# Finer interleaving of the second projection in two mixture-of-experts layers, a longer filler, and earlier work on the Pool engine

## Chip, cores and metric

The kernel runs on one core of a Trainium2 chip, in one launch. The metric is the device time of one execution in microseconds (us). The engines are PE (TensorE; PEld is its weight load), DVE (VectorE), ACT (ScalarE), POOL (GpSimd) and SP (SyncE, which here only issues DMAs).

## The reference, cut to what matters

Four blocks follow each other. Each is a "conv" part (attention over channels, dilated neighbourhood attention, a mixed 3x3 convolution, a codebook lookup) and then a mixture-of-experts layer ("layer 0" to "layer 3" here). There are 2048 tokens of 64 channels. The layers that the change touches are 0 and 2, which are the same:

```python
t = t + _moe(_ln_t(t), router_w, w1, b1, w2, b2)        # layers 0 and 2

def _moe(tokens, router_w, w1, b1, w2, b2):              # 8 experts, top 2, 64 -> 64 -> 64
    probs = softmax(tokens @ router_w.T)
    combine = the two largest probs of a token, divided by their sum, else 0
    out = tokens                                         # the skip
    for e in range(8):
        h = gelu(tokens @ w1[e] + b1[e], approximate=False)
        out = out + combine[:, e:e + 1] * (h @ w2[e] + b2[e])
    return out
```

## The kernel before, in words

Every engine has its own program, written out in order; semaphores tie them together (`wait_ge` waits, `then_inc` signals). The residual stream `res` lies in SBUF as 128 partitions (tokens) by 16 tiles by 64 channels. In a mixture layer all experts run over all tokens, in 16 units k: 4 chunks of 512 tokens times U = 4 pairs of experts. Layers 0 and 2 (the list `SPREAD`) treat a unit in these steps:

- `first(k)` (L1487): two PE matmuls (high and low half of the weight, L1501 and L1502) of 128 channels by 512 tokens into one of banks 0 to 3; ACT then writes the gelu into `deep[:, k, :]` (L544). It waits for the gelu of unit k-4.
- `spread(k)` (L1505, matmul L1510): PE spreads the routing weights of the unit over the 128 rows into bank 4 or 5. It waits until unit k-2 has been weighted, which frees the bank.
- the weighting (L974, DVE): `deep[:, k, :]` times that bank, in place; it signals `weighted`.
- `turned_second(k)` (L1544): the second projection in fp32. Its matmuls write only 64 columns of the array at a time (two halves, L1558; 4 records a unit), and before the first unit of a chunk come four short fp16 ones for the bias (L1553). It waits for `weighted` of its unit.
- `copy_out(c)` (L500, the ACT copy L506), `turn_back(c)` (L1563, two fp32 transposes L1568) and `residual(c)` (L960, DVE L966) bring a finished chunk c back to token order and add it to `res`.
- `early_norm(step)` (L786, DVE): pieces of the next norm's statistics (L793 for steps 0 to 7), placed between the weightings of late units.

The order on PE in the loop of `moe(m)` (L1609) is written by hand: in round k come spread(k), first(k+10), from k = 7 every fourth round a turn_back, and in rounds 5, 9, 13 and 17 the turned_second of four units at once (units 0 to 3, 4 to 7, 8 to 11 and 12 to 15). In layer 0, `residual_transposed(0, 0)` is issued in round 14 and the first two `project_raw` in round 16, ahead of the last four turned_second. DVE's order is in `turned_units` (L957), ACT's in `moe` (L520): all 16 gelus, and then the copies of the chunks.

Ahead of the loop PE computes the routing logits, the first four `first`, then `keep_warm(n)` (L1435): n matmuls of 128x512 with a result that nobody reads; then four more `first`, and the transposes of the routing weights (L1591), which wait for DVE's routing (its last step is L935). These feed the copies that `spread` needs.

Ahead of the routing, `split` makes fp16 halves of the normalized tokens: ACT rounds (L485), DVE subtracts to get the low half (L743: both inputs, `xn` and `xt`, lie in SBUF), PE transposes (L1422).

POOL (L320 on): `add_skips(m)` (L378) adds `xn` to `res` in four pieces (L383; both inputs in SBUF) once the norm is done (`src_ready`), and so that residual(0) may follow (`skip_added`). Before, it also waits for `b2_ready`, which DVE signals at the end of the routing. In layer 0 come then splits of later weights and other small preparations, and the zeroing of padding for the attention block (`pads_set`, L460), which waits for the first `project_raw` (`kv1_out`) and for all of layer 0's second projections (`second_out`).

Of the kernel before, what the change touches and what calls it, by code (L numbers as in the profile page):

```python
# [47 lines left out]
SPREAD = [0, 2]  # L48
# [27 lines left out]
def metaformer(nc: bass.Bass, dram, codebook, out):  # L76
# [6 lines left out]
    with ctx:  # L83
# [170 lines left out]
        first_unit = [chunks * sum(units[:m]) for m in range(4)]  # L254
# [65 lines left out]
        def _(pool):  # L320
# [57 lines left out]
            def add_skips(m):  # L378

                for c in range(chunks):  # L380
                    t = slice(4 * c, 4 * c + 4)
                    pool.wait_ge(S["src_ready"], chunks * SPL.index(f"ln{2 * m + 1}") + chunks)
                    nc.gpsimd.tensor_tensor(res[:, t, :], res[:, t, :], xn[:, t, :], ALU.add)\  # L383
                        .then_inc(S["skip_added"], 1)
# [55 lines left out]
            def done(ins):  # L440
# [2 lines left out]
                ins.then_inc(S["prepared"], 1)  # L443
                pool.wait_ge(S["prepared"], prepared[0])

            pool.wait_ge(S["b2_ready"], 1)
            add_skips(0)
            scale_weights(["convw", "cbT"])
            weight_lows(["convw", "cbT"])
            mix_weights()  # L450
# [3 lines left out]
            phi_sums()  # L454

            pool.wait_ge(S["kv1_out"], 1)
            pool.wait_ge(S["second_out"], first_unit[1])
            for i, d in enumerate(DILS):
                for x in ((-d, NT) if d < PADX else (-d,)):
                    nc.gpsimd.memset(planes(rows3(1, 0, x), 6 if d < PADX else 7, d, 16 * i, 16 * i + 16), 0.0)\  # L460
# [2 lines left out]

            nc.gpsimd.tensor_tensor(cb2, K["cbT"], K["cbT"], ALU.mult).then_inc(S["cb_sq"], 1)

            pool.wait_ge(S["b2_ready"], 2)
            add_skips(2)

            for x in range(NT):
# [8 lines left out]
        def _(act):  # L478
# [41 lines left out]
            def moe(m):  # L520
# [19 lines left out]
                if m in SPREAD:  # L540
                    for k in range(N):
                        n = first_unit[m] + k
                        act.wait_ge(S["h_out"], n + 1)
                        nc.scalar.activation(deep[:, k, :], bank[k % 4][:, :], ACT.Gelu,  # L544
                                             bias=K[f"b1_{m}"][:, k % units[m]:k % units[m] + 1],
                                             scale=1 / WSCALE).then_inc(S["act_out"], 1)
                        if k == 4:
                            act.wait_ge(S["comb_T"], 2 * SPREAD.index(m) + 1)
                            nc.scalar.activation(cT[0:2 * E, 0:1024], bank[4][0:2 * E, :].bitcast(fp16), ACT.Copy)\
                                .then_inc(S["comb_act"], 1)  # L550
                    copy_out(m, 0)
                    copy_out(m, 1)
                    copy_out(m, 2)
                    if m == 0:
                        channels_in(0, 0)
                    copy_out(m, chunks - 1)
                    if m == 0:
                        return
                    high(f"ln{2 * m + 2}", 0)
                    high(f"ln{2 * m + 2}", 1)  # L560
                    return
# [141 lines left out]
        def _(dve):  # L703
# [253 lines left out]
            def turned_units(m):  # L957
                U, N = units[m], chunks * units[m]

                def residual(c):  # L960

                    done = SPREAD.index(m) * chunks + c
                    dve.wait_ge(S["acc_T"], done + 1)
                    dve.wait_ge(S["skip_added"], done + 1)
                    t = slice(4 * c, 4 * c + 4)
                    V.scalar_tensor_tensor(res[:, t, :],  # L966
                                           bank[6 + c % 2][:, 256:512].rearrange("p (t c) -> p t c", c=C),
                                           1 / CSCALE, res[:, t, :], ALU.mult, ALU.add).then_inc(S["acc_in"], 1)

                for k in range(N):  # L970
                    n = first_unit[m] + k
                    dve.wait_ge(S["act_out"], n + 1)
                    dve.wait_ge(S["cb_out"], spreads(m) + k + 1)
                    V.tensor_tensor(deep[:, k, :], deep[:, k, :], bank[4 + k % 2][:, :], ALU.mult)\  # L974
                        .then_inc(S["weighted"], 1)
                    if k == 8:
                        residual(0)
                    if k == 9:
                        dve.wait_ge(S["acc_in"], SPREAD.index(m) * chunks + 0 + 1)
                        for step in range(4):  # L980
                            early_norm(step)
                    if k == 12:
                        residual(1)
                        dve.wait_ge(S["acc_in"], SPREAD.index(m) * chunks + 1 + 1)
                        for step in range(4, 8):
                            early_norm(step)
                    if k > 12:
                        for step in range(4 * k - 44, 4 * k - 40):
                            early_norm(step)
                residual(2)  # L990
                if m == 0:
                    dve.wait_ge(S["vec_step"], steps[0])
                    project_in(0)
                    residual(3)
                    dve.wait_ge(S["acc_in"], SPREAD.index(m) * chunks + chunks)
                    return
                for step in range(20, 24):
                    early_norm(step)
                dve.wait_ge(S["src_ready"], chunks * SPL.index(f"ln{2 * m + 2}") + 2)
                low(f"ln{2 * m + 2}", 0)  # L1000
                low(f"ln{2 * m + 2}", 1)
                residual(3)
                dve.wait_ge(S["acc_in"], SPREAD.index(m) * chunks + chunks)
# [405 lines left out]
        def _(pe):  # L1409
# [25 lines left out]
            def keep_warm(n, unused=7):  # L1435

                for _ in range(n):
                    T.matmul(bank[unused][:, :], xs[:, 0:P], xs[:, 0:512], start=True, stop=True)  # L1438
# [40 lines left out]
            def moe(m):  # L1479
# [101 lines left out]

                for k in range(early_units):
                    first(k)
                keep_warm(4 if m in SPREAD else 12)
                if m in SPREAD:
                    for k in range(early_units, 8):
                        first(k)
# [19 lines left out]
                if m in SPREAD:  # L1607
                    pe.wait_ge(S["consts_set"], 5)
                    for k in range(N + 2):  # L1609
                        if k < N:  # L1610
                            spread(k)
                        if k + AHEAD < N:
                            first(k + AHEAD)
                        if k >= 7 and k % U == 3:
                            turn_back(k // U - 1)
                        if k >= 5 and k % U == 1:
                            for j in range(k - 5, k - 1):
                                turned_second(j)
                        if m == 0 and k == 14:
                            residual_transposed(0, 0)  # L1620
                        if m == 0 and k == N:
                            project_raw(0)
                            project_raw(1)
                    if m == 0:
                        pe.wait_ge(S["weighted"], n0 + N)
                        project_raw(2)
                    turn_back(chunks - 1)
                    return
# [369 lines left out]
```

## Time and profile before

| | us |
|---|---|
| median of 3 runs | 435.2 (434.88 to 437.75) |
| the profiled execution | 437.75 |
| its span on the core | 435.9 |
| PE busy | 353.3 (81%) |
| DVE busy | 369.8 (85%) |
| ACT busy | 211.2 (48%) |
| POOL busy | 132.5 (30%) |

The profiled execution is the longest of the three runs; 1.85 us of it lie outside the span. All times "at 322.81" and the like are microseconds from the start of the span. PE's share counts filler matmuls too, and PE, DVE and ACT overlap, so that busy shares alone don't say what sets the end. Instructions on one engine overlap a little in the records: the time that one takes in a row of equal ones is less than its own duration.

### The profile page before, as it was taken

Reading aid. Unit: us, or ns where it says so; the run is one execution under the profiler, and the core shown is the slowest. Engines: PE = TensorE matmul, PEld = TensorE weight load, DVE = VectorE, ACT = ScalarE, POOL = GpSimd, SP = SyncE. Lnnn points to the kernel's source line nnn. Section 1 sums busy time; section 2 is a strip of 40 time slices with the busy share of each in tenths; the row PEclk is TensorE's granted clock in tenths of the full one; section 3 lists DMA queues with packets and bytes.
Section 4 is the critical chain, followed back from the end, with each engine's and each line's share of the span. In section 5 each row is a group of like instructions: output and inputs, shape, how many; then the busy total and the mean of one; then the engine's idle time right before and its main releaser. Section 6 shows DMA issues by size and latency. Waiting matters only on the chain.

```text
span 435.9 us, 8933 instructions
## 1 busy us (share of the span) xinstructions
PE 353.3 (81%) x3328; PEld 202.5 (46%) x3328; DVE 369.8 (85%) x1259; ACT 211.2 (48%) x396; POOL 132.5 (30%) x166
## 2 busy tenths in 40 slices
PE   7879989879987577999999988903699689179994
PEld 3347434536774333666666655601344222036663
DVE  3987877899997787899999997788867967888997
ACT  2493474312103225888887854400481243039993
POOL 4000038200000002888888760000020027404542
PEclk9899999989999689999999999965799865589999
DMA  8900000000000000000000000000000001000000
GB/s 329 407 11 2 0 3 1 4 1 2 0 0 2 1 2 0 2 2 5 2 2 3 2 3 2 0 1 2 1 2 0 1 5 27 18 2 2 14 16 24
DMA packets 2939, 9.73 MB, mean 22 GB/s; under 512 B 593, under 2 KB 1233, under 8 KB 2769
## 3 DMA queue, kind: packets, MB, share of 16 engines
q1 hardware_dynamic: 1376, 5.23, 3.0%
q10 hardware_dynamic: 1008, 3.42, 2.0%
q0 software_dynamic: 512, 0.53, 0.6%
q8 instruction: 26, 0.43, 0.4%
q14 instruction: 17, 0.13, 0.1%
HBM read 8.63 MB, written 0.52 MB: 21 GB/s over the span
## 4 chain that ended last, share of the span: by engine, by line
PE 28%; DVE 23%; issue 5%; ACT 3%; POOL 1%; DMA 1%; DVEq 0%; ACTq 0%
PE bank L1501 8%; PE bank L1502 7%; DVE both L1024 6%; PE bank L1532 6%; PE bank L1897 2%; PE bank L1895 2%; DVE hx L1368 2%; DVE rs L1346 2%; DVE rs L1366 2%; ACT kvx_mem L536 1%; DVE bst L758 1%; DVE xn L781 1%; DVE kvx_mem L974 1%; DVE xn L783 1%; PE bank L1558 1%
## 5 line engine op out<-in xcount | busy, mean ns | idle before, releaser
L365 POOL TENSOR_TENSOR kvx_mem<-kvx_mem 128x512 f16<-128x512 f32 x64 | 74.3, 1164 | 99.0 <-ACT kvx_mem L577 99.0
L1438 PE MATMUL bank<-xs 128*128 128x512 f16 x157 | 43.7, 438 | 34.8 <-DVE bst L758 33.4
L1532 PE MATMUL bank<-w_high,kvx_mem 128*128 128x64 f16 x768 | 59.4, 193 | 3.4 <-POOL kvx_mem L365 1.8
L1532 PEld LDWEIGHTS bank<-w_high,kvx_mem 128*128 128x128 f16 x768 | 52.4, 98 | 15.1 <-POOL kvx_mem L375 2.9
L1532 PE MATMUL bank<-w_low,kvx_mem 128*128 128x64 f16 x768 | 59.3, 193 | 0.0
L1501 PE MATMUL bank<-xs,w_high 128*128 128x512 f16 x128 | 51.1, 399 | 5.9 <-DVE kvx_mem L1078 2.7
L1532 PEld LDWEIGHTS bank<-w_low,kvx_mem 128*128 128x128 f16 x768 | 49.0, 98 | 7.3
L1502 PE MATMUL bank<-xs,w_low 128*128 128x512 f16 x128 | 50.9, 398 | 0.0
L1078 DVE SCALAR_TENSOR_TENSOR kvx_mem<-kvx_mem,bank 128x512 f32<-128x512 f32 x64 | 43.6, 683 | 4.9 <-ACT kvx_mem L572 3.8
L572 ACT ACTIVATE kvx_mem<-bank 128x512 f32<-128x512 f32 x64 | 38.0, 596 | 19.1 <-PE bank L1502 19.0
L1438 PEld LDWEIGHTS bank<-xs 128*128 128x128 f16 x157 | 16.7, 110 | 59.3 <-DVE bst L758 35.1
L383 POOL TENSOR_TENSOR both<-both,xn 128x256 f32<-128x256 f32 x8 | 5.5, 723 | 113.1 <-DVE b2s L939 113.1
L577 ACT ACTIVATE kvx_mem<-kvx_mem 128x512 f16<-128x512 f32 x64 | 39.7, 622 | 0.3 <-DVE kvx_mem L1078 0.3
L485 ACT ACTIVATE xt<-xn 128x256 f16<-128x256 f32 x24 | 8.8, 416 | 61.4 <-DVE xn L783 60.0
L536 ACT ACTIVATE kvx_mem<-bank,pack_r 128x512 f32<-128x512 f32 x64 | 37.0, 855 | 0.0
L375 POOL TENSOR_TENSOR kvx_mem<-kvx_mem 128x512 f16<-128x512 f32 x16 | 18.9, 1180 | 35.0 <-ACT kvx_mem L536 35.0
L1024 DVE SCALAR_TENSOR_TENSOR both<-bank,rp,both 128x64 f32<-128x64 f32 x128 | 27.4, 275 | 1.8
L974 DVE TENSOR_TENSOR kvx_mem<-kvx_mem,bank 128x512 f32<-128x512 f32 x32 | 21.0, 684 | 8.0 <-PE bank L1510 8.0
L471 POOL DMA_INDIRECT kvx_mem<-in_codebook,ix x16 | 15.4, 965 | 39.6 <-DVE ix L1392 36.2
L1501 PE MATMUL bank<-xs,wu_high 128*128 128x512 f16 x64 | 24.5, 383 | 0.0
L1502 PE MATMUL bank<-xs,wu_low 128*128 128x512 f16 x64 | 24.5, 383 | 0.0
L1501 PEld LDWEIGHTS bank<-xs,w_high 128*128 128x128 f16 x128 | 12.9, 101 | 15.0 <-ACT kvx_mem L544 6.8
(365 smaller groups left out, 777.6 us busy)
## 6 DMA issues: line engine op xcount, KB each, us to landing
kvx_mem<-in_m SPq DMA_DIRECT2D x1, 2560.0 KB, 13.7
pack_l<-in_l ACTq DMA_DIRECT2D x1, 898.5 KB, 19.0
kvx_mem<-in_m SPq DMA_DIRECT2D x1, 768.0 KB, 19.0
pack_c<-in_c ACTq DMA_DIRECT2D x1, 648.0 KB, 5.7
pack_l<-in_l SPq DMA_DIRECT2D x1, 586.5 KB, 15.4
pack_x<-in_x SPq DMA_DIRECT2D x1, 512.0 KB, 5.5
pack_half<-in_half ACTq DMA_DIRECT2D x1, 512.0 KB, 7.7
pack_c<-in_c ACTq DMA_DIRECT2D x1, 512.0 KB, 14.0
```

Source lines behind the costliest of these rows:

```text
L365: nc.gpsimd.tensor_tensor(gl[:, n % DEPTH, :], gw[:, n % DEPTH, :], gh[:, n % DEPTH, :], ALU.subtract).then_inc(S["unit_low_pool"], 1)
L375: nc.gpsimd.tensor_tensor(gl[:, n % DEPTH, :], g[:, n % DEPTH, :], gh[:, n % DEPTH, :], ALU.subtract).then_inc(S["unit_low_pool"], 1)
L536: nc.scalar.activation(dst[:, n % DEPTH, :], bank[k % 4][:, :], ACT.Gelu, bias=K["b1_3"][:, k % units[m]:k % units[m] + 1], scale=1 / WSCA ...
L572: nc.scalar.activation(g[:, n % DEPTH, :], bank[k % 2][:, :], ACT.Silu, scale=1 / WSCALE)\
L577: nc.scalar.activation(gh[:, n % DEPTH, :], gw[:, n % DEPTH, :], ACT.Copy)\
L974: V.tensor_tensor(deep[:, k, :], deep[:, k, :], bank[4 + k % 2][:, :], ALU.mult)\
L1024: last = V.scalar_tensor_tensor(res[:, x, :], bank[4 + j % 4][:, 64 * t:64 * t + 64], rp[:, x, e:e + 1], res[:, x, :], ALU.mult, ALU.add)
L1078: V.scalar_tensor_tensor(gw[:, (n0 + k) % DEPTH, :], g[:, (n0 + k) % DEPTH, :], CSCALE / WSCALE, bank[2 + k % 2][:, :], ALU.mult, ALU.mult ...
L1438: T.matmul(bank[unused][:, :], xs[:, 0:P], xs[:, 0:512], start=True, stop=True)
L1501: T.matmul(dst[:, :], WH[name][:, P * un:P * un + P], x, start=True, stop=False)
L1502: mm = T.matmul(dst[:, :], WL[name][:, P * un:P * un + P], x, start=False, stop=True)
L1532: mm = T.matmul(out_bank[:, at + 64 * t:at + 64 * t + 64], part[:, n % DEPTH, P * t:P * t + P], w[f"w2_{m}"][:, 64 * un:64 * un + 64], sta ...
```

## The change

The skips on POOL no longer wait for the end of the routing (nor, in layer 2, for anything but the norm); the zeroing of the padding no longer waits for `second_out`; ACT copies chunk 0 out after gelu 13 instead of after gelu 15; residual(0), the first four statistics and residual(1) come one unit earlier on DVE; the filler ahead of the loops of layers 0 and 2 has 12 matmuls instead of 4; and PE issues turned_second(k-2) in each round k from 2 on, instead of four units at once. In layer 0 residual_transposed(0, 0) comes in round 13.

```diff
--- before.py
+++ after.py
@@ -443,8 +443,8 @@
                 ins.then_inc(S["prepared"], 1)
                 pool.wait_ge(S["prepared"], prepared[0])
 
+            add_skips(0)
             pool.wait_ge(S["b2_ready"], 1)
-            add_skips(0)
             scale_weights(["convw", "cbT"])
             weight_lows(["convw", "cbT"])
             mix_weights()
@@ -454,7 +454,6 @@
             phi_sums()
 
             pool.wait_ge(S["kv1_out"], 1)
-            pool.wait_ge(S["second_out"], first_unit[1])
             for i, d in enumerate(DILS):
                 for x in ((-d, NT) if d < PADX else (-d,)):
                     nc.gpsimd.memset(planes(rows3(1, 0, x), 6 if d < PADX else 7, d, 16 * i, 16 * i + 16), 0.0)\
@@ -463,7 +462,6 @@
 
             nc.gpsimd.tensor_tensor(cb2, K["cbT"], K["cbT"], ALU.mult).then_inc(S["cb_sq"], 1)
 
-            pool.wait_ge(S["b2_ready"], 2)
             add_skips(2)
 
             for x in range(NT):
@@ -548,7 +546,8 @@
                             act.wait_ge(S["comb_T"], 2 * SPREAD.index(m) + 1)
                             nc.scalar.activation(cT[0:2 * E, 0:1024], bank[4][0:2 * E, :].bitcast(fp16), ACT.Copy)\
                                 .then_inc(S["comb_act"], 1)
-                    copy_out(m, 0)
+                        if k == 13:
+                            copy_out(m, 0)
                     copy_out(m, 1)
                     copy_out(m, 2)
                     if m == 0:
@@ -973,14 +972,15 @@
                     dve.wait_ge(S["cb_out"], spreads(m) + k + 1)
                     V.tensor_tensor(deep[:, k, :], deep[:, k, :], bank[4 + k % 2][:, :], ALU.mult)\
                         .then_inc(S["weighted"], 1)
+                    if k == 7:
+                        residual(0)
                     if k == 8:
-                        residual(0)
-                    if k == 9:
                         dve.wait_ge(S["acc_in"], SPREAD.index(m) * chunks + 0 + 1)
                         for step in range(4):
                             early_norm(step)
+                    if k == 11:
+                        residual(1)
                     if k == 12:
-                        residual(1)
                         dve.wait_ge(S["acc_in"], SPREAD.index(m) * chunks + 1 + 1)
                         for step in range(4, 8):
                             early_norm(step)
@@ -1581,7 +1581,7 @@
 
                 for k in range(early_units):
                     first(k)
-                keep_warm(4 if m in SPREAD else 12)
+                keep_warm(12)
                 if m in SPREAD:
                     for k in range(early_units, 8):
                         first(k)
@@ -1613,10 +1613,9 @@
                             first(k + AHEAD)
                         if k >= 7 and k % U == 3:
                             turn_back(k // U - 1)
-                        if k >= 5 and k % U == 1:
-                            for j in range(k - 5, k - 1):
-                                turned_second(j)
-                        if m == 0 and k == 14:
+                        if k >= 2:
+                            turned_second(k - 2)
+                        if m == 0 and k == 13:
                             residual_transposed(0, 0)
                         if m == 0 and k == N:
                             project_raw(0)
```

## Rows read from the trace of the kernel before

**Rows 1.** The page, part 4: chain that ended last, by engine, by line.

```profile
PE 28%; DVE 23%; issue 5%; ACT 3%; POOL 1%; DMA 1%; DVEq 0%; ACTq 0%
PE bank L1501 8%; PE bank L1502 7%; DVE both L1024 6%; PE bank L1532 6%; PE bank L1897 2%; PE bank L1895 2%; DVE hx L1368 2%; DVE rs L1346 2%; DVE rs L1366 2%; ACT kvx_mem L536 1%; DVE bst L758 1%; DVE xn L781 1%; DVE kvx_mem L974 1%; DVE xn L783 1%; PE bank L1558 1%
```

**Rows 2.** The weighting L974, by source: what its idle time ended on (us, times).

```profile
  PE bank L1510: 8.0, 6
```

**Rows 3.** Timeline, layer 2's loop: start, us, engine line operation, count [idle before <-releaser].

```profile
322.81 3.93 DVE L974 TENSOR_TENSOR kvx_mem<-kvx_mem,bank 128x512 f32<-128x512 f32 x6 [1.44 <-PE bank L1510]
...
325.99 0.38 PE L1502 MATMUL bank<-xs,w_low 128*128 128x512 f16 x1
...
326.30 0.41 PE L1553 MATMUL bank<-cT,b2s 128*64 128x256 f16 x4
...
326.54 1.89 PE L1558 MATMUL bank<-kvx_mem,pack_w 128*64 128x256 f32 x16
...
328.37 0.60 PE L1510 MATMUL bank<-cT,pack_half 128*128 128x512 f16 x2
...
328.87 1.93 DVE L974 TENSOR_TENSOR kvx_mem<-kvx_mem,bank 128x512 f32<-128x512 f32 x3 [2.13 <-PE bank L1510]
...
331.64 1.00 DVE L793 BATCH_NORM_STATS2 bst<-both 128x6 f32<-128x64 f32 x4
```

**Rows 4.** Timeline, the end of layer 2's loop on DVE.

```profile
336.32 0.67 DVE L974 TENSOR_TENSOR kvx_mem<-kvx_mem,bank 128x512 f32<-128x512 f32 x1
...
339.19 0.68 DVE L974 TENSOR_TENSOR kvx_mem<-kvx_mem,bank 128x512 f32<-128x512 f32 x1
...
343.46 0.42 DVE L966 SCALAR_TENSOR_TENSOR both<-bank,both 128x256 f32<-128x256 f32 x1
```

**Rows 5.** Timeline, the end of layer 0's loop.

```profile
81.03 1.89 PE L1558 MATMUL bank<-kvx_mem,pack_w 128*64 128x256 f32 x16
...
83.88 0.42 DVE L966 SCALAR_TENSOR_TENSOR both<-bank,both 128x256 f32<-128x256 f32 x1 [0.65 <-PE bank L1568]
```

**Rows 6.** Timeline, the start of layer 2.

```profile
315.78 1.91 PE L1438 MATMUL bank<-xs 128*128 128x512 f16 x4
...
317.49 0.63 PE L1501 MATMUL bank<-xs,w_high 128*128 128x512 f16 x1
...
317.94 0.36 DVE L935 SCALAR_TENSOR_TENSOR c<-rp,c 128x64 f16<-128x64 f32 x2
318.20 0.38 PE L1501 MATMUL bank<-xs,w_high 128*128 128x512 f16 x1
...
319.59 1.06 PE L1591 MATMUL bank<-pack_half,c 128*16 128x128 f16 x16
```

**Rows 7.** Windows there: PE, PEld, DVE, ACT, POOL busy; granted clock; DMA.

```profile
316.00:318.00 2.00, 2.00 (x6) 0.69 (x5) 2.00 (x17) 1.63 (x3) 0.00 (x0) 0.50 0.00 0
318.00:320.00 2.00, 2.00 (x16) 0.96 (x15) 0.60 (x4) 0.69 (x1) 1.28 (x2) 0.98 0.00 0
```

**Rows 8.** Timeline, the start of layer 0.

```profile
56.72 1.03 PE L1438 MATMUL bank<-xs 128*128 128x512 f16 x4
...
58.95 0.39 PE L1501 MATMUL bank<-xs,w_high 128*128 128x512 f16 x1 [1.20 <-ACT kvx_mem L544]
```

**Rows 9.** Timeline, layer 2: the split into halves (DVE) and the skip (POOL).

```profile
308.84 1.43 DVE L743 TENSOR_TENSOR xt<-xn,xt 128x256 f16<-128x256 f32 x4
...
318.72 2.77 POOL L383 TENSOR_TENSOR both<-both,xn 128x256 f32<-128x256 f32 x4 [59.51 <-DVE b2s L939]
```

**Rows 10.** Timeline, layer 3: POOL and DVE both subtract SBUF tiles.

```profile
394.52 0.69 DVE L1109 TENSOR_TENSOR kvx_mem<-kvx_mem 128x512 f16<-128x512 f32 x1
```

**Rows 11.** The same stretch, POOL alone.

```profile
394.73 1.50 POOL L375 TENSOR_TENSOR kvx_mem<-kvx_mem 128x512 f16<-128x512 f32 x1 [18.20 <-ACT kvx_mem L536]
```

**Rows 12.** Timeline, layer 1, DVE alone.

```profile
254.37 0.80 DVE L743 TENSOR_TENSOR xt<-xn,xt 128x256 f16<-128x256 f32 x1
```

**Rows 13.** The same stretch, POOL alone.

```profile
253.73 1.16 POOL L365 TENSOR_TENSOR kvx_mem<-kvx_mem 128x512 f16<-128x512 f32 x1 [0.17 <-ACT kvx_mem L577]
```

## The prediction

> **What bounds the kernel now.** I read the chain of waits first. PE holds 28% of it and DVE 23%, no line over 8%, the fp32 second projection (L1558) and the weighting (L974) 1% each [rows 1]: a relay between two engines, in which a stage is worth only what it passes on. Next, the weighting by source: DVE stood idle for 8.0 us in 6 places until a spread matmul came [rows 2]. The timeline of layer 2 names the first two: 1.44 us at the loop's start and 2.13 us while PE issues sixteen fp32 matmuls in a row, from 326.54 on; the spreads behind them start at 328.37, and the weighting follows 0.50 us later [rows 3]. Layers 0 and 2 being alike, the third place is 8.0 / 2 - 1.44 - 2.13 = 0.43 us. So 2.56 us a layer is what grouping by four costs DVE, and all that issuing one unit at a time could give back. Behind it DVE has no gap: weighting 13 starts at 336.32 and weighting 15 at 339.19, with pieces of the norm between them, and the last residual at 343.46 [rows 4]. What delays weighting 13 delays all that follows.
>
> **The change, part by part: PE's loop.** No matmul is added, but PE changes its kind of work more often. The spread and `first` fill 128 columns of the array, the second projection 64. Two spreads in a row take 0.60 us and one 0.38, so a spread costs PE 0.22. From the last full matmul (325.99) to the first narrow one is 0.31: 0.10 more. The four bias matmuls take 326.54 - 326.30 = 0.24. The sixteen last 1.89 - 0.38 = 1.51 us from first to last start, thus 0.43 for a unit of four; the last pair starts at 328.05, and the spread 0.32 behind it, 0.10 over the pair's own 0.22 [rows 3]. Before, this happens once each way for four units; now in each round. A round from 6 on costs 0.22 + 0.10 + 0.43 + 0.10 = 0.85 us, above DVE's own 3.93 / 6 = 0.65 a weighting [rows 3], and a round with a `first` 0.43 more, 1.28.
>
> Walk it, with weighting 0 at zero. Weightings 1 and 2 follow at 0.65 and 1.3. Round 2 now also holds the bias and unit 0: weighting 3 at 1.3 + 1.28 + 0.24 = 2.8. Rounds 3 to 5 give 4.1, 5.4 and 6.7 for weighting 6, which stood at 328.87 - 322.81 = 6.06 [rows 3]. Weighting 7 comes at 6.7 + 0.85 + 0.24 = 7.8, and weighting 8 behind a turn_back (0.2) at 8.8; it ends at 9.5. From here DVE is the slower one: four statistics (1.0), weightings 9, 10 and 11, residual(1) (0.34), weighting 12, four more statistics (1.0), weighting 13 at 14.4. Before it was 336.32 - 322.81 = 13.5 [rows 3, 4]. The stall isn't removed but spread over weightings 3 to 8, 0.9 us longer. After weighting 13 both kernels have the same DVE work. Layer 2: +0.9.
>
> Layer 0 gets something back. There the last four units stood behind the last weighting (1.89 us, from 81.03), and the last residual waited 0.65 us for them [rows 5]. Now only unit 15 does, and the 0.65 goes: 0.9 - 0.65 = +0.3. In layer 2 unit 15 stood alone there already, and DVE's norm pieces hide it.
>
> The Trainium skill, "TensorE: Matmul & The Clock Gate", section "Step-by-step: what each phase is for", says that PE pulls a weight load ahead of running matmuls when the row groups don't conflict or the load goes to the background buffer. By that rule a change of kind would cost nothing: this is rival (4). The 0.10 on either side of the burst speaks against it here [rows 3].
>
> **The filler.** In layer 2 the four fillers start at 315.78 and the matmul behind them at 317.49: 0.43 each, the clock granted being 0.50, the level of 1.2 GHz; from about 318 it is 0.98, that of 2.4 GHz, after PE had been busy without a gap since before 316 [rows 6, 7]. The transposes of the routing weights start at 319.59, though DVE's last routing step runs at 317.94 [rows 6]: PE is already late there, and nothing covers eight more. At the full clock a filler takes (1.03 - 0.38) / 3 = 0.22 [rows 8]; if the clock comes up where it did, eight cost 8 x 0.22 = +1.7, if it stays down 8 x 0.43 = 3.4. In layer 0 the clock is up; the four end by 57.6, and PE stood idle 1.20 us until 58.95 [rows 8]. Eight more end at 59.4, 0.4 late for one `first`; but those behind it wait for ACT's gelus one after the other, and make it up. I take 0 (at most 0.4).
>
> **The skips on POOL.** Four additions, 2.77 us [rows 9], with nobody waiting in either place. But they move to the moment at which the norm is done, and there DVE runs the four subtractions of `split` (308.84, 1.43 us) [rows 9], on which PE's transposes, the logits and the routing hang. Both read two SBUF tiles, and the trace shows such a pair excluding each other. In layer 3 DVE's subtraction ran until 395.21; POOL's, begun at 394.73, took 1.50 us and ended 1.02 after that [rows 10, 11]. In layer 1 POOL's ran until 254.89; DVE's, issued at 254.37, took 0.80 where four take 1.43, and ended 0.28 after it [rows 9, 12, 13]. So POOL holds the way about 1.02 us for 512 columns, an estimated 0.51 for these 256, and DVE 0.28. If they alternate, DVE's four last about 0.42 + 3 x (0.51 + 0.28) = 2.8 instead of 1.43: +1.4 in each layer. The bounds: 0 if DVE's four keep the way, and 2.77 if each waits for a whole addition. No row shows two full queues side by side; I take the alternation, since each row here shows the waiting engine served when the other ends. Both layers: +2.8 (0 to 5.5).
>
> The skill's "SBUF — State Buffer", section "Who interferes with whom", says the same of a DVE instruction with two SBUF inputs and a GpSimd one that reads SBUF, and that the second to issue blocks until the first has finished. With POOL first at each turn, the upper bound would hold.
>
> **The other edits, at nothing.** Copying chunk 0 out behind gelu 13 holds ACT until unit 3 is done, but gelus 14 and 15 are wanted only at the loop's end, and ACT has 48% work. Residual(0) one unit earlier fits into DVE's wait for spread 8. The zeroing of the padding starts up to a microsecond or two earlier, and DVE needs it only in the attention block. POOL's later preparations in layer 0 come 2.8 us earlier, beside weightings that read one SBUF tile and one bank.
>
> **The sum.** 0.3 + 0.9 + 1.7 + 2.8 = +5.7 us. The profiled execution (435.9 of span, 1.85 around it) would go from 437.75 to 443.4; it is the longest of the three, and from their median the time is 435.2 + 5.7 = 440.9.
>
> **The rivals.** (1) DVE keeps the way and POOL waits: only +2.9, 438.1. For it: DVE's four are queued with no gap and reach it first or at once with POOL. Against it: the two delayed rows. (2) The clock stands at 2.4 GHz at the start of layer 2. The first `first` starts at 315.78 - 8 x 0.43 = 312.3; eight of them and twelve fillers take 8 x 0.43 + 12 x 0.22 = 6.1 us, until 318.4, just when the routing ends [rows 6]. The fillers cost nothing, and the 1.2 us by which the transposes were late go as well: 5.7 - 1.7 - 1.2 = +2.8, 438.0. For it: the runs differ by 2.9 us without any change, so something moves. Against it: the row says 0.50. (3) It stays low through all twelve: 1.7 more, 442.6. (4) A change of kind costs PE nothing. The walk without it (rounds 2 to 5 at 1.08, the later at 0.65) has weighting 8 at 7.7 and weighting 13 at 13.3: -0.2 in layer 2, -0.2 - 0.65 in layer 0, so -1.0 in place of +1.2, and 435.2 + 3.5 = 438.7. (5) Faster: DVE goes through both loops at its own pace. The stalls go (2 x -2.56), layer 0's last wait too (-0.65), and neither POOL nor the filler costs anything: 435.2 - 5.8 = 429.4. It decides if no round costs PE more than 0.65 us. For it: 0.22 + 0.43 is just that. Against it: the 0.10 twice, and rounds 2 to 5, which hold 1.08 of work even without.
>
> **How the numbers follow.** A measurement of this kernel can tell about 1% (4.35 us) from no change. Chances: forecast 0.42, rival (1) 0.21, (2) 0.11, (3) 0.09, (4) 0.07, (5) 0.10. The forecast and (3) lie above 439.55: slower 0.51; (1), (2) and (4) within 1%, 0.39; faster 0.10. The range must hold (1) to (4) and the contention's upper bound (443.6): 435.5 to 444.5 leaves out (5) and the ends. Within the slower cases alone it is 439 to 444.5.
>
> **What would show it.** In the profile after: the four L743 in front of layers 0 and 2 take 2.5 to 3 us with L383 beside them (1.43 again is rival 1). L974 waits for L1510 some six times in a layer, and weighting 13 starts 14.4 us behind weighting 0 (13.3 is rival 4, 11 rival 5). From round 8 on the spreads stand 0.85 apart where DVE isn't late. In layer 2 the transposes L1591 start 3.3 us behind DVE's last routing step, now 1.65 (near 0.4 is rival 2, 5.0 rival 3). The whole is wrong if the time falls below 435.5.

## The result, and the profile after

The change makes the kernel slower. After: 448.22 us, the median of 4 runs (447.77 to 449.42). Before, on the same chip: 435.56 us, the median of 4 (434.88 to 437.75). The ratio is 1.0286, with an interval of 1.0244 to 1.0328. The direction was forecast; the size is more than twice the forecast 5.7 us and lies outside the range.

The profiled execution of after took 446.91 us with a span of 445.1, 9.2 us more than the one of before. The medians differ by 12.7, because the two profiled executions lie on opposite sides of their medians: before's 437.75 is its longest, after's is below its shortest other run. Executions of one and the same kernel differ by up to 3.5 us (before, over 23 runs: 434.46 to 437.99), and the longer ones mostly have a lower mean granted clock (0.896 at 437.99, 0.920 at 434.46). So the stages below are compared within profiles, and effects of a microsecond or two between kernels by ratios with intervals.

I read the chain of waits first, as before [rows 1]: by line the subtraction of `split` (now L742) has come in. The lines of after are one or two lower than those of before.

```profile
PE bank L1501 7%; PE bank L1502 7%; DVE both L1024 6%; PE bank L1532 6%; PE bank L1896 2%; PE bank L1894 2%; DVE hx L1368 2%; DVE rs L1346 2%; DVE rs L1366 2%; DVE xt L742 1%; PE bank L1558 1%; ACT kvx_mem L534 1%; DVE bst L757 1%; POOL kvx_mem L469 1%; PE bank L1510 1%
```

**The split.** The timelines of layer 0 (first two lines; POOL was there 0.01 us earlier) and of layer 2 (DVE first by 0.04):

```profile
51.37 3.32 POOL L383 TENSOR_TENSOR both<-both,xn 128x256 f32<-128x256 f32 x4 [43.43 <-DVE xn L782]
51.38 3.59 DVE L742 TENSOR_TENSOR xt<-xn,xt 128x256 f16<-128x256 f32 x4
...
315.05 3.02 DVE L742 TENSOR_TENSOR xt<-xn,xt 128x256 f16<-128x256 f32 x4
315.09 3.56 POOL L383 TENSOR_TENSOR both<-both,xn 128x256 f32<-128x256 f32 x4 [49.73 <-DVE xn L782]
...
315.53 0.40 PE L1422 MATMUL bank<-pack_half,xt 128*128 128x128 f16 x4 [2.50 <-DVE xt L742]
...
316.40 0.40 PE L1422 MATMUL bank<-pack_half,xt 128*128 128x128 f16 x4 [0.47 <-DVE xt L742]
```

Where DVE's four took 1.43 us alone [rows 9], they take 3.59 and 3.02 beside POOL's. POOL's four take 3.3 to 3.6 where they took 2.77. PE's transposes, one group behind each subtraction, come 0.87 us apart: the two engines take turns. Where POOL is first, DVE's four take 0.57 longer, which is what one piece of POOL's costs DVE; 0.29 is left of a turn for DVE itself.

**The filler.** Windows of layer 0 (PE, PEld, DVE, ACT, POOL busy; granted clock; DMA), first one of before, then those of after:

```profile
58.00:60.00 2.00, 1.05 (x4) 0.23 (x4) 2.00 (x18) 1.99 (x6) 0.00 (x0) 1.00 0.01 4
```

```profile
54.00:56.00 2.00, 0.80 (x8) 0.45 (x8) 1.51 (x3) 0.75 (x1) 0.69 (x1) 1.00 0.00 0
56.00:58.00 2.00, 1.75 (x37) 1.30 (x38) 0.92 (x7) 0.00 (x0) 0.00 (x0) 0.99 0.03 8
58.00:60.00 2.00, 2.00 (x7) 0.61 (x6) 2.00 (x16) 1.51 (x3) 0.00 (x0) 0.50 0.02 4
60.00:62.00 2.00, 2.00 (x8) 0.81 (x7) 2.00 (x17) 1.99 (x6) 0.00 (x0) 0.66 0.01 4
```

The timeline there, before and after:

```profile
60.55 0.36 DVE L935 SCALAR_TENSOR_TENSOR c<-rp,c 128x64 f16<-128x64 f32 x2
...
62.29 0.68 DVE L942 COPY cT<-bank 16x1024 f16<-16x1024 f16 x1 [1.04 <-PE bank L1591]
```

```profile
57.91 0.58 PE L1501 MATMUL bank<-xs,w_high 128*128 128x512 f16 x1
...
59.57 3.65 PE L1438 MATMUL bank<-xs 128*128 128x512 f16 x12
...
62.62 0.36 DVE L934 SCALAR_TENSOR_TENSOR c<-rp,c 128x64 f16<-128x64 f32 x2
...
65.97 0.68 DVE L941 COPY cT<-bank 16x1024 f16<-16x1024 f16 x1 [2.65 <-PE bank L1591]
```

Windows and timeline of layer 2, after:

```profile
322.00:324.00 2.00, 2.00 (x6) 0.76 (x5) 2.00 (x17) 1.99 (x4) 0.00 (x0) 0.50 0.01 4
324.00:326.00 2.00, 2.00 (x10) 0.84 (x9) 2.00 (x17) 1.64 (x3) 0.00 (x0) 0.95 0.00 0
```

```profile
323.79 2.96 PE L1438 MATMUL bank<-xs 128*128 128x512 f16 x12
...
325.96 0.36 DVE L934 SCALAR_TENSOR_TENSOR c<-rp,c 128x64 f16<-128x64 f32 x2
...
328.41 1.06 PE L1591 MATMUL bank<-pack_half,c 128*16 128x128 f16 x16
```

In layer 0 the granted clock, 1.00 all through this stretch before, is at 0.50 (1.2 GHz) from 58 to 60 and on its way back from 60 to 62. It has fallen before the first filler: the `first` matmul at 57.91 already takes 0.58 us instead of 0.38, and the fillers start at 59.57. The first of them follow each other at 0.43 us, the later ones at 0.22. DVE's last routing step is at 62.62, and the copy of the transposed routing weights at 65.97, 3.35 later; before it was 1.74. In layer 2 the clock comes up early in the fillers, in 324 to 326 (before in 318 to 320, [rows 7]); from the last routing step to the transposes there are 2.45 us, before 1.65 [rows 6].

**The loop.** The weighting (L973) by source, and the timeline of layer 2's loop:

```profile
  PE bank L1510: 9.3, 12
```

```profile
331.63 1.98 DVE L973 TENSOR_TENSOR kvx_mem<-kvx_mem,bank 128x512 f32<-128x512 f32 x3 [1.44 <-PE bank L1510]
...
335.29 0.39 PE L1510 MATMUL bank<-cT,pack_half 128*128 128x512 f16 x1
...
335.73 0.38 PE L1502 MATMUL bank<-xs,w_low 128*128 128x512 f16 x1
...
336.04 0.65 PE L1558 MATMUL bank<-kvx_mem,pack_w 128*64 128x256 f32 x4
336.62 0.39 PE L1510 MATMUL bank<-cT,pack_half 128*128 128x512 f16 x1
...
340.18 0.39 PE L1510 MATMUL bank<-cT,pack_half 128*128 128x512 f16 x1
...
340.67 0.69 DVE L973 TENSOR_TENSOR kvx_mem<-kvx_mem,bank 128x512 f32<-128x512 f32 x1
...
341.08 0.39 PE L1510 MATMUL bank<-cT,pack_half 128*128 128x512 f16 x1
...
346.22 0.67 DVE L973 TENSOR_TENSOR kvx_mem<-kvx_mem,bank 128x512 f32<-128x512 f32 x1
...
349.10 0.68 DVE L973 TENSOR_TENSOR kvx_mem<-kvx_mem,bank 128x512 f32<-128x512 f32 x1
...
353.36 0.41 DVE L965 SCALAR_TENSOR_TENSOR both<-bank,both 128x256 f32<-128x256 f32 x1
```

The long stall of [rows 3] is gone, and six smaller ones a layer add up to more (9.3 us against the 8.0 of [rows 2]). A round with a `first` takes 1.33 us from spread to spread, one without it 0.90. Weighting 15 starts 17.47 us behind weighting 0, where it was 339.19 - 322.81 = 16.38 [rows 3, 4]; the last residual then follows after 4.26, as before.

**The end of layer 0.** The one thing that I hadn't looked for. The timeline of before, then that of after:

```profile
81.47 0.17 DVE L816 TENSOR_SCALAR step_part<-rstd 128x8 f32<-128x8 f32 x1
...
83.06 2.21 POOL L460 MEMSET kvx_mem<- 128x96 f32 x7 [5.78 <-PE bank L1558]
```

```profile
85.57 0.68 DVE L973 TENSOR_TENSOR kvx_mem<-kvx_mem,bank 128x512 f32<-128x512 f32 x1
...
86.25 2.26 DVE L815 TENSOR_SCALAR step_part<-rstd 128x8 f32<-128x8 f32 x1
86.28 2.21 POOL L459 MEMSET kvx_mem<- 128x96 f32 x7 [9.67 <-PE bank L1475]
...
90.02 0.41 DVE L965 SCALAR_TENSOR_TENSOR both<-bank,both 128x256 f32<-128x256 f32 x1
```

L815 is a `tensor_scalar` on 128x8 numbers in `early_norm`, which takes 3/8 of the estimate of 1/std. It took 2.26 us beside the seven memsets by which POOL zeroes the padding, and ended as they did. Before, the same instruction took 0.17 us at 81.47, and the memsets began at 83.06.

Stage by stage, in us, from the profiles of the two kernels (marks are starts on DVE; "norm" is the start of its last step, L783 before and L782 after):

| from, to | before | after | more |
|---|---|---|---|
| layer 0: norm, copy of `xs` | 3.75 | 5.60 | 1.85 |
| layer 0: last routing step, copy of the transposed weights | 1.74 | 3.35 | 1.61 |
| layer 0: weighting 0, weighting 15 | 16.39 | 17.48 | 1.09 |
| layer 0: weighting 15, last residual | 3.08 | 4.45 | 1.37 |
| last residual of layer 0, norm of layer 2 | 223.50 | 223.56 | 0.06 |
| layer 2: norm, copy of `xs` | 3.39 | 5.20 | 1.81 |
| layer 2: last routing step, copy of the transposed weights | 2.75 | 3.55 | 0.80 |
| layer 2: weighting 0, weighting 15 | 16.38 | 17.47 | 1.09 |
| layer 2: weighting 15, last residual | 4.27 | 4.26 | 0 |

With 0.21 at the start that is 9.9 us at the last residual of layer 2; the 92 us behind it were 0.7 shorter, which leaves the 9.2 of the spans.

### The profile page after: what moved, and what is told of

It reads as the page before. It is cut to its first block, busy times and chain, and to the rows that moved or that the text cites. A ratio compares the mean times of both kernels' runs of the same rounds, so it can differ in the third digit from the quotient of the medians.

```text
span 445.1 us, 8962 instructions
## 1 busy us (share of the span) xinstructions
PE 357.3 (80%) x3344; PEld 203.0 (46%) x3344; DVE 376.0 (84%) x1259; ACT 211.6 (48%) x396; POOL 133.8 (30%) x166
## 4 chain that ended last, share of the span: by engine, by line
PE 28%; DVE 22%; issue 5%; ACT 3%; POOL 1%; DMA 1%; DVEq 0%; ACTq 0%
PE bank L1501 7%; PE bank L1502 7%; DVE both L1024 6%; PE bank L1532 6%; PE bank L1896 2%; PE bank L1894 2%; DVE hx L1368 2%; DVE rs L1346 2%; DVE rs L1366 2%; DVE xt L742 1%; PE bank L1558 1%; ACT kvx_mem L534 1%; DVE bst L757 1%; POOL kvx_mem L469 1%; PE bank L1510 1%
## 5 line engine op out<-in xcount | busy, mean ns | idle before, releaser
L1438 PE MATMUL bank<-xs 128*128 128x512 f16 x173 | 48.0, 437 | 36.1 <-DVE bst L757 34.7
L1438 PEld LDWEIGHTS bank<-xs 128*128 128x128 f16 x173 | 18.6, 111 | 63.8 <-DVE bst L757 36.4
L383 POOL TENSOR_TENSOR both<-both,xn 128x256 f32<-128x256 f32 x8 | 6.9, 888 | 93.2 <-DVE xn L782 93.2
L973 DVE TENSOR_TENSOR kvx_mem<-kvx_mem,bank 128x512 f32<-128x512 f32 x32 | 21.6, 684 | 9.9 <-PE bank L1510 9.3
L1558 PE MATMUL bank<-kvx_mem,pack_w 128*64 128x256 f32 x128 | 20.2, 397 | 0.9 <-DVE kvx_mem L973 0.9
```

The lines of the kernel that those rows point to most:

```text
L1558: mm = T.matmul(acc[64 * h:64 * h + 64, 0:256], K[f"w2_{m}"][:, 64 * un:64 * un + 64], tile_pairs(deep[:, k, :])[:, h], start=False, stop= ...
```

## The experiments

The theory after this reading: four causes, each with its price (the skips 1.8 us a layer, the filler 0.8 in layer 2 and 1.6 in layer 0, the loop 1.1 a layer less 0.6 in layer 0, the memsets 2). The rivals are named with each run.

**Only the order of PE's loop** (with DVE's and ACT's edits that belong to it), everything else as before. Of the edit:

```diff
-                        if k >= 5 and k % U == 1:
-                            for j in range(k - 5, k - 1):
-                                turned_second(j)
+                        if k >= 2:
+                            turned_second(k - 2)
```

> The kernel before with one unit of the second projection a round, chunk 0 copied out behind gelu 13 and the residuals one unit earlier, the padding still waiting for second_out. Change-of-kind theory: weighting 0 to weighting 13 takes 14.6 us in both layers instead of 13.5; layer 0 gives 0.65 back at its end; time +1.5 us (0.35%). If the interleaving pays by itself and only the other edits cost: below the kernel before.

Measured: 436.61 us, ratio 1.0008 (0.9985 to 1.0031). From weighting 0 to weighting 15 it is 17.48 and 17.47, as in after; from there to the last residual of layer 0 it is 2.50, where it was 3.08. So the loop's price is 1.09 in layer 2 and 1.09 - 0.58 = 0.51 in layer 0, 1.6 us together. The ratio shows less: the upper end of its interval is 0.31%, 1.4 us, and its middle next to nothing. Where the rest is given back, no run shows. In this kernel the memsets still wait for all second projections. They start one microsecond behind the `tensor_scalar`, and it takes 0.17:

```profile
82.75 0.17 DVE L817 TENSOR_SCALAR step_part<-rstd 128x8 f32<-128x8 f32 x1
...
83.75 2.21 POOL L460 MEMSET kvx_mem<- 128x96 f32 x7 [6.27 <-PE bank L1560]
```

**Only the skips moved**, everything else as before:

```diff
+            add_skips(0)
             pool.wait_ge(S["b2_ready"], 1)
-            add_skips(0)
...
-            pool.wait_ge(S["b2_ready"], 2)
             add_skips(2)
```

> The kernel before with only the two skips moved to the end of the norm. If POOL and DVE take turns reading SBUF: the four L743 last 3.2 to 3.6 us instead of 1.43 in front of layers 0 and 2, the copy L753 behind them starts 1.8 us later in each, and the time is 3.6 us (0.8%) above the kernel before. If the contention were harmless: L743 at 1.43, time unchanged. If the stretched split also lets the clock fall in layer 0, the window 58 to 61 us shows 0.5, and 0.2 to 1 us come on top.

Measured: 441.02 us, ratio 1.0110 (1.0085 to 1.0135), 4.5 us. The profile has the pairs of after, and nothing else of it: the split stages are 5.61 and 4.98, the routing stages 1.74 and 2.62, the granted clock 1.00 in every window from 54 to 62. The two split stages hold 3.5 us more than before's; of the rest of the 4.5, up to 1 us, the profile gives no account.

```profile
51.19 3.32 POOL L383 TENSOR_TENSOR both<-both,xn 128x256 f32<-128x256 f32 x4 [43.39 <-DVE xn L782]
51.20 3.59 DVE L742 TENSOR_TENSOR xt<-xn,xt 128x256 f16<-128x256 f32 x4
...
310.32 3.02 DVE L742 TENSOR_TENSOR xt<-xn,xt 128x256 f16<-128x256 f32 x4
310.37 3.56 POOL L383 TENSOR_TENSOR both<-both,xn 128x256 f32<-128x256 f32 x4 [50.32 <-DVE xn L782]
```

**Only the filler** (twelve in front of every layer, everything else as before):

```diff
-                keep_warm(4 if m in SPREAD else 12)
+                keep_warm(12)
```

> The kernel before with only 12 fillers instead of 4. Filler theory: nothing in layer 0, where the clock stays at 2.4 GHz and PE waits for ACT; in layer 2 +1.7 if the clock comes up where it did, +0.8 if it comes up sooner: 0.2 to 0.4% above before. If the 1.6 us that the changed kernel lost between routing and spread in layer 0 came from the filler alone, and not from the clock that fell behind the stretched split, layer 0 shows +1.6 here as well, and the time is 0.7% up.

Measured: 438.01 us, ratio 1.0030 (0.9998 to 1.0063), which can't be told from no change. In layer 0 the twelve cost nothing: the clock stays at 1.00 and the routing stage at 1.74. In layer 2 the stage is 3.29 where it was 2.75, but there it varies with the clock and not only with the fillers: over the seven profiles with twelve fillers it lasts from 1.69 us (after with the skips back, below; clock at 1.00 from 310 on) to 4.52, over the four with four fillers from 1.38 to 2.75.

**Skips and filler together**, to see whether layer 0's loss of clock is the work of both:

```diff
+            add_skips(0)
             pool.wait_ge(S["b2_ready"], 1)
-            add_skips(0)
...
-            pool.wait_ge(S["b2_ready"], 2)
             add_skips(2)
...
-                keep_warm(4 if m in SPREAD else 12)
+                keep_warm(12)
```

> The kernel before with the two skips moved and 12 fillers. If they only add: +1.1% and +0.3% give 1.014. If they make each other worse through the clock in layer 0: 1.6 us more, 1.018, with 3.3 us from the last routing step to the copy in layer 0 where each alone had 1.74.

Measured: 441.98 us, ratio 1.0128 (1.0093 to 1.0163). In the profiled execution the clock falls here too, and the routing stage of layer 0 is 3.35 instead of 1.74:

```profile
54.00:56.00 2.00, 0.79 (x8) 0.45 (x8) 1.50 (x2) 0.59 (x1) 0.53 (x1) 1.00 0.00 0
56.00:58.00 2.00, 1.90 (x36) 1.26 (x37) 0.93 (x7) 0.00 (x0) 0.00 (x0) 0.79 0.03 8
58.00:60.00 2.00, 2.00 (x6) 0.68 (x5) 2.00 (x16) 1.67 (x3) 0.00 (x0) 0.50 0.01 4
```

But this execution, at 444.46, was the longest of five; the other four took 441.6 to 442.2. And the median is no more than the two single changes add up to (1.0110 and 1.0030). The longer stage in layer 0 (2.86 to 3.36 us) is there in all five profiles that have both edits (after, its repeat, this one, and below after with the padding's wait put back and after with another instruction) and in none that has one of them; how often it comes in executions without a profile, the medians don't say.

The fillers don't bring the clock down, though. In all five profiles it falls ahead of them: the first slow matmul of `first` starts at 57.91 in after and at 56.95 to 57.27 in the other four, the first filler at 59.57 and at 59.94 to 60.32. Up to the fillers the kernel with only the skips moved has the same program as this one, and in its one profile the clock stayed up. So the clock falls there in five of the six profiles with the skips moved, and in none of the seven without. What the low clock costs with four fillers behind it, no profile shows.

**After, with the skips back behind the routing:**

```diff
             pool.wait_ge(S["b2_ready"], 1)
+            add_skips(0)
...
+            pool.wait_ge(S["b2_ready"], 2)
             add_skips(2)
```

> The changed kernel with both skips waiting for the end of the routing again. Contention theory: the split takes 1.43 us again, so layers 0 and 2 start 1.8 and 1.7 us earlier, and with it the fillers of layer 0 cost nothing, as the clock stays up (1.74 us from the last routing step to the copy): 5 to 5.5 us (1.2%) less than the changed kernel. If the 1.6 us of layer 0 belong to the fillers alone: only 3.5 us less, and 3.3 us there.

Measured: 441.61 us, ratio 1.0129 (1.0088 to 1.0170), against 1.0274 of after in the same series. The subtractions take 1.43 us again, and the routing stage of layer 0 is at 1.73, though twelve fillers stand ahead of it. The memsets still hold the small instruction:

```profile
51.28 1.43 DVE L743 TENSOR_TENSOR xt<-xn,xt 128x256 f16<-128x256 f32 x4
...
83.03 2.25 DVE L816 TENSOR_SCALAR step_part<-rstd 128x8 f32<-128x8 f32 x1
83.06 2.21 POOL L459 MEMSET kvx_mem<- 128x96 f32 x7 [5.32 <-PE bank L1476]
```

So the skips' move, with what the clock does behind it, is the largest part of the loss, and the 2.2 us at the end of layer 0 have nothing to do with it.

**After, with the padding's wait put back.** A rival to "the memsets hold DVE" is that the instruction waits for something else that comes at that time. The wait was put back into after, not taken out of before: there the second projections of units 12 to 15 come last and read what the memsets overwrite, so that direction wasn't tried.

```diff
             pool.wait_ge(S["kv1_out"], 1)
+            pool.wait_ge(S["second_out"], first_unit[1])
```

> The changed kernel with the wait for second_out in front of the zeroing put back. If the seven memsets shut DVE's tensor_scalar L815 out: L815 at 0.17 us instead of 2.26, and the time 2.1 us (0.5%) below the changed kernel, 1.024 of the kernel before in place of 1.029. If L815 was long for another reason: no change against the changed kernel.

Measured: 444.62 us, ratio 1.0199 (1.0154 to 1.0244). The memsets start one microsecond behind the small instruction, and nothing waits:

```profile
86.01 0.16 DVE L816 TENSOR_SCALAR step_part<-rstd 128x8 f32<-128x8 f32 x1
...
87.01 2.21 POOL L460 MEMSET kvx_mem<- 128x96 f32 x7 [10.64 <-PE bank L1559]
```

**After, with another instruction in that place.** The memsets stay where they are; 3/8 of 1/std is taken by a two-operand form with the same result (the minimum of 3/8 of a positive value and the value itself):

```diff
-                    last = V.tensor_scalar_mul(part, y, 3.0 / 8)
+                    last = V.scalar_tensor_tensor(part, y, 3.0 / 8, y, ALU.mult, ALU.min)
```

> The changed kernel with L815, a tensor_scalar of 128x8, written as a scalar_tensor_tensor with the same result (the smaller of 3/8 y and y, which is positive). If the memsets shut out only that form of DVE instruction: it takes 0.17 us beside the memsets, weighting 15 to the last residual of layer 0 takes 2.5 us instead of 4.45, and the time falls by 2 us against the changed kernel on this chip. If the memsets shut out any DVE instruction on SBUF: L815 or the one behind it still lasts 2 us, and nothing is gained.

Measured: 444.89 us, ratio 1.0196 (1.0147 to 1.0244). The memsets start 0.03 us behind it, just as in after, and it takes 0.16:

```profile
86.13 0.16 DVE L815 SCALAR_TENSOR_TENSOR step_part<-rstd 128x8 f32<-128x8 f32 x1
86.16 2.21 POOL L459 MEMSET kvx_mem<- 128x96 f32 x7 [9.66 <-PE bank L1475]
```

From weighting 15 to the last residual it is 2.49 us in this kernel and 2.50 in the one before, 1.95 less than in after. Two different cures for one suspected cause give the same time. (With intervals of 0.45% either way the ratios alone would hardly tell the 2 us; the stages do, and the three profiles with `tensor_scalar` beside the memsets all have it at 2.25 or 2.26 us.) The cause is shown: beside these memsets `tensor_scalar` is shut out, `scalar_tensor_tensor` on the same numbers is not.

**After once more**, without an edit, as the common measure of the last kernel, of the one with the skips back and of the one with skips and filler, which ran in one series with it.

> The changed kernel once more, beside the next three on one chip. The parts alone gave about +1.1%, +0.3% and +0.1%, and the padding some 2 to 3 us: if they only add up, 1.022; if the fillers and the stretched split make each other worse (the clock falling in layer 0 and the fillers then run at half of it), 1.026 to 1.029 as measured first, with the clock at 0.5 somewhere between 57 and 62 us and 3.3 us instead of 1.74 between the last routing step and the copy of the routing weights.

Measured: 447.98 us, ratio 1.0274 (1.0229 to 1.0319). All stages are those of after within a few hundredths, but for the split of layer 2 (4.98), the routing stages (2.86 and 3.38) and the long stretch between the two layers (222.76 for 223.56).

**Seven groups instead of four or sixteen.** If DVE waits for where the groups stand, and a change of kind costs PE 0.10 us each way, then groups of one to four units, issued in later rounds, should shorten the waits without the price of sixteen. This order has more groups than before (seven for four), and fewer than after. It is written as a table, the round for each unit:

```diff
+                    ROUND = [6, 8, 8, 8, 10, 10, 10, 10, 12, 12, 12, 13, 15, 15, 17, 17]
+                    BACK = [10, 12, 15]
...
-                        if k >= 7 and k % U == 3:
-                            turn_back(k // U - 1)
-                        if k >= 5 and k % U == 1:
-                            for j in range(k - 5, k - 1):
+                        if k in BACK:
+                            turn_back(BACK.index(k))
+                        for j in range(N):
+                            if ROUND[j] == k:
                                 turned_second(j)
```

On DVE residual(0) and the first four statistics come one weighting later than before, residual(1) one earlier.

> The kernel before, with another order by hand in the loop of layers 0 and 2: the second projections still in groups where that spares PE changes of kind, but issued behind rounds 6 (one), 8 (three), 10 (four), 12 (three), 13, 15 (two) and 17 (two), the turn_backs of units behind rounds 10, 12 and 15, and DVE's norm pieces and residuals one or two weightings later. Theory (a change of kind costs PE 0.10 us each way, DVE's pace otherwise 0.65 us a weighting): the two waits of DVE become shorter, and the two layers together end about 2.7 us earlier (42.18 to 39.43 us by the walk), time ratio 0.994. Rival (the loop isn't bound by the sum of those costs but by the units' gelus behind ACT): no change, 1.000. Rival (PE's groups of four still stand in front of a spread for 1.9 us and the norm pieces moved later lie bare at the end): 0.5 to 1 us slower a layer, 1.003.

Measured: 434.36 us, ratio 0.9958 (0.9936 to 0.9980). From weighting 0 to 15 it takes 15.41 and 15.40 us where it took 16.39 and 16.38, and the end of layer 0 2.80 for 3.08: 2.26 us, of the 2.7 expected. The weighting's waits by source, 6.0 us where before had 8.0:

```profile
  PE bank L1511: 6.0, 8
```

**No filler in layer 2**, else as before, and **both of the last two**:

```diff
-                keep_warm(4 if m in SPREAD else 12)
+                keep_warm(12 if m in DIRECT else 4 if m == 0 else 0)
```

> The kernel before without any filler matmul in front of layer 2 (4 there before; layer 0 keeps 4). Theory (in layer 2 PE is late for the transposes of the routing weights, and four fillers at 1.2 GHz are 4 x 0.43 = 1.7 us of that; without them the transposes start 1.2 us earlier if the clock comes up where it did): routing to transposed weights 2.75 -> about 1.6 to 1.7 us in layer 2, time ratio 0.997. Rival (the fillers bring the clock up and what they cost is given back): the clock comes up later, the interval stays at 2.7 or more and the ratio is 1.000 or above.

> Both of the last two together. Theory: the gains add, 2.7 + 1.2 = about 3.9 us, ratio 0.991. Rival: the clock at the start of layer 2 stays down without the fillers and the gain of the order alone is left, 0.994 or nearer to 1.

Measured: 435.63 us, ratio 0.9993 (0.9975 to 1.0010), and 433.11 us, ratio 0.9933 (0.9910 to 0.9957). The routing stage of layer 2 is 1.38 and 1.37 in the two profiles, but 1.38 as well in the profile of the seven groups with its four fillers: in that execution the clock was at 1.00 from 312 on. So no profile shows that the four fillers by themselves lengthen the stage, and removing them alone gains nothing that can be told from zero. The last kernel, 0.67% below before, is the fastest of this study; what it owes to the missing fillers on top of the order is within the intervals.

## Why the prediction was wrong in size

By its own steps, with what the profiles show in their place:

- **PE's loop, sized a little low.** Forecast: +0.9 and, in layer 0, +0.3. Measured in the stages: 1.09 and 1.09 - 0.58 = 0.51. The walk held: six stalls a layer, weighting 8 at 9.04 (forecast 8.8), weighting 13 at 14.6 (14.4), and 0.65 given back in layer 0 came as 0.58. The rounds took 1.33 and 0.90 us where I had 1.28 and 0.85. Into the narrow matmuls a change costs the 0.10 that I took (335.73 to 336.04 is 0.31); out of them, from the unit's start to the spread it is 0.58, which is 0.43 + 0.15. I had read that 0.10 behind a burst of sixteen. Rival (4), with its free change of kind, is out; the order in seven groups, worked out with the 0.10, gained 2.26 us of the 2.7 expected, though with DVE's pieces moved as well.
- **The skips, right in kind, too low in size.** Forecast: alternation, +1.4 a layer. Measured: alternation, and four subtractions of 3.59 and 3.02 us instead of 1.43, +2.16 and +1.59. (The stages of the table give 1.85 and 1.81: the first one is 5.60 or 5.61 in all six profiles with the move, but anything from 3.44 to 4.10 in the seven without, 3.75 in before's; and after's second is 0.22 longer than the 4.98 of the five other profiles with the move.) DVE's turn is 0.29, where I took 0.28; POOL's was 0.57, not 0.51, and where POOL comes first it is paid four times, not three. Rival (1), DVE keeping the way, and the bound of 2.77 are both out. What the Trainium skill says in "SBUF — State Buffer", section "Who interferes with whom", that issue order decides who blocks, agrees with these pairs, one instruction at a time.
- **The filler, in neither layer as forecast.** Layer 2: +1.7 forecast, +0.8 in the profile of after, where the clock came up while they ran, +0.54 with the filler alone; and 1.06 less than before in the profile of after with the skips back (1.69 for 2.75), in which the clock was at 1.00 from 310 on, as rival (2) has it. One profile doesn't give the price here. In layer 0 I took 0, and alone it is 0. Together with the stretched split it was 1.61 in the profile. The step that failed is "in layer 0 the clock is up": I took the clock for given, but the skips, by spreading the subtractions, leave PE busy for 0.80 us of the two from 54 to 56, and the clock then went to 0.50, 1.7 us ahead of the first filler. The edits were costed one by one, and the time was lost in the profiles that have both: PE, late from the low clock, had eight more matmuls to run before the transposes. That idle PE brings the clock down is argued, not shown: with the skips alone PE was as idle there (0.77), and in that profile the clock stayed.
- **The padding, the step that failed outright.** Under "the other edits, at nothing" stood that the zeroing starts earlier and DVE needs it only in the attention block. True, and not the question: what DVE runs beside it was. It cost 1.95 us in the profile and 0.7 to 0.8% in the ratios (1.0274 against 1.0199 and 1.0196, each with 0.45 either way), the largest miss. That part of the prediction had looked at POOL's later preparations beside DVE's weightings, but not at the memsets beside the norm.

The sum of the stages, against 5.7: loop 1.6, skips 3.66, filler 0.8 + 1.61, padding 1.95, together 9.6. The first two are the forecast's terms, 1.2 and 2.8, mis-sized by 1.3 together; 1.95 came from a term set to zero; and the filler's place was wrong more than its sum. Of the 12 to 12.7 us between medians the rest stays open. The single ratios add up to some 2.3% (1.1 + 0.3 + 0.1 + 0.8), the change as a whole is 2.7 to 2.9%, with an interval of 0.45 either way.

Of the observables, the six waits a layer were met, and the spacing of the spreads (0.90 for 0.85) and the subtractions (3.02 and 3.59 for 2.5 to 3) were near. The transposes in layer 2, forecast 3.3 us behind the routing, were 2.45 behind, between rival (2) and the forecast.

## What to carry to other kernels

Before moving work on POOL to an earlier time "because nobody waits for it", list what DVE runs beside it in the new place and in which forms: in their old place the memsets had no `tensor_scalar` beside them, and cost nothing. A stall of 2.1 us in one piece isn't worth breaking into sixteen if each piece brings its own changes of kind; seven groups in later rounds won 0.4% where the full interleaving won nothing. And edits should be costed together where they meet on one engine: the twelve fillers cost layer 0 nothing by themselves, and behind the stretched split they did.

## What the runs showed that was not expected

A DVE instruction of 0.17 us on 128x8 fp32 numbers took 2.26 us beside seven POOL memsets in a row, which read nothing. It wasn't let in between two of them, while pairs of two-input instructions change places at each instruction (0.86 us a round). The Trainium skill, "SBUF — State Buffer", section "Who interferes with whom", says that `tensor_scalar` can enter a mode in which DVE also uses the port pair that it shares with GpSimd, and that the two then contend. The 2.26 us agree with this, but whether the instruction ran in that mode, no run here shows; the form that was not held, `scalar_tensor_tensor`, took 0.16 us beside the same memsets. Whether the memsets' sheer closeness keeps DVE out, no run here shows either.
